# Memory attention with the turned maxima placed behind a look at two heads

**Trace summary.** The page is one execution under the profiler, slowest core; times in us unless marked ns, Lnnn a source line. Parts: engine busy times, 40 slices in busy tenths (PEclk is TensorE's granted clock), DMA queues, the critical chain, the costliest instruction groups (busy, mean ns, idle before and its releaser), DMA issues. The chain is left out here.

```text
span 4780.8 us, 75879 instructions
## 1 busy us (share of the span) xinstructions
PE 3821.7 (80%) x28979; PEld 2194.7 (46%) x28979; DVE 3405.9 (71%) x5269; ACT 2397.6 (50%) x3237; POOL 1424.3 (30%) x1078
## 2 busy tenths in 40 slices
PE   5740887999999999999983748849985858888873
PEld 3630445666666666666652424424433422222222
DVE  5478665778777877878784247667755658888868
ACT  2120224666666666666661125526662437776772
POOL 0000432666666666666673340000000000000000
PEclk6565898999999999999996769969996869999996
DMA  0010840000000000000002163145521342332300
GB/s 20 1 55 0 182 129 28 1 15 15 1 15 1 15 1 15 1 15 1 1 1 89 54 165 50 24 81 83 84 36 34 83 83 46 51 47 49 51 2 9
DMA packets 155463, 194.79 MB, mean 41 GB/s; under 512 B 23685, under 2 KB 117502, under 8 KB 154468
## 3 DMA queue, kind: packets, MB, share of 16 engines
q1 hardware_dynamic: 144068, 167.17, 17.5%
q0 software_dynamic: 9856, 22.67, 1.8%
q10 hardware_dynamic: 1184, 0.12, 0.0%
HBM read 145.03 MB, written 42.42 MB: 39 GB/s over the span
## 5 line engine op out<-in xcount | busy, mean ns | idle before, releaser
L3127 POOL TENSOR_TENSOR arena<-arena 128x512 f32<-128x512 f32 (+1 forms) x768 | 1133.0, 1477 | 630.1 <-ACT arena L3081 575.9
L2574 ACT ACTIVATE arena<-ps 128x1024 f32<-128x1024 f32 (+1 forms) x688 | 703.1, 1023 | 329.4 <-PE ps L2499 319.0
L2592 DVE TENSOR_REDUCE arena<-ps 128x2 f32<-128x826 f32 (+1 forms) x576 | 564.9, 981 | 183.4 <-PE ps L2445 175.1
L3143 DVE TENSOR_TENSOR arena<-arena 128x1024 f32<-128x1024 f32 (+1 forms) x448 | 653.1, 1497 | 34.9 <-ACT arena L3110 34.9
L3165 DVE TENSOR_TENSOR arena<-ps,arena 128x512 f32<-128x512 f32 (+1 forms) x768 | 530.3, 691 | 109.1 <-ACT arena L3075 75.6
L2445 PE MATMUL ps<-arena 48*128 48x413 bf16 (+3 forms) x1920 | 436.5, 334 | 132.2 <-DVE arena L2592 64.3
L3075 ACT ACTIVATE arena<-ps 128x1024 f32<-128x1024 f32 (+1 forms) x448 | 410.4, 960 | 200.6 <-PE ps L3003 194.2
L3081 ACT ACTIVATE arena<-arena 128x1024 f32<-128x1024 f32 (+1 forms) x448 | 425.0, 992 | 60.4 <-DVE arena L3143 57.9
L2518 PE MATMUL ps<-arena 128*9 128x256 f32 (+2 forms) x5504 | 436.1, 389 | 10.2 <-ACT arena L2562 7.4
L3003 PE MATMUL ps<-arena 64*128 64x256 f32 (+1 forms) x3328 | 427.4, 391 | 5.8 <-ACT arena L3097 1.3
L3017 PE MATMUL ps<-arena 128*64 128x256 f32 (+1 forms) x3328 | 411.1, 387 | 6.5 <-ACT arena L3081 6.5
(11 more groups left out here) (661 smaller groups left out, 5341.3 us busy)
## 6 DMA issues: line engine op xcount, KB each, us to landing
arena<-ctx_parts SPq DMA_DIRECT2D x96, 200.1 KB
arena<-ctx_parts SPq DMA_DIRECT2D x192, 100.1 KB
arena<-fs_rows SPq DMA_DIRECT2D x128, 128.0 KB, 7.2
arena<-in_ctx_feat SPq DMA_DIRECT2D x8, 1601.0 KB, 6.4
arena<-in_ctx SPq DMA_DIRECT2D x16, 768.0 KB
arena<-diff_att_stack SPq DMA_DIRECT2D x60, 192.0 KB, 6.6
ctx_parts<-arena SPq DMA_DIRECT2D x24, 400.2 KB, 7.7
arena<-in_ctx_feat SPq DMA_DIRECT2D x8, 800.5 KB, 9.4
```

The lines of the kernel that those rows point to most:

```text
L2574: act.activation(self.prob[0:rows, u % 3, :], self.ps[0:rows, 2 * (u % 2):2 * (u % 2) + 2, :].rearrange("p n c -> p (n c)"), ACT.Exp).then ...
L2592: ins = dve.tensor_reduce(dst[:, :, j // 2], self.ps[:, 4:6, 0:hi - lo], AX.X, ALU.max)
L3127: pool.tensor_tensor(acc[0:rows, u % 2, :], before, sc[0:rows, u % 2, t, :], ALU.add).then_inc(added, 1)
L3143: dve.tensor_tensor(e, e, mb[0:rows, u % 2, None, :].to_broadcast([rows, n, 2 * S]), ALU.subtract).then_inc(sub_done, 1)
```

**Timings so far.**

| what | us |
| --- | --- |
| median of 3 runs | 4791.35 |
| lowest and highest | 4788.69, 4794.55 |
| the profiled execution | 4782.92 |
| its span in the profile | 4780.8 |

**Task.**

```python
def _L2_xattn_ref(memory, query, seq_mask, b):
    H = 8; depth = 128 // H
    Q = _split_heads(query, H) * depth ** (-0.5)
    k_mem, v_mem = jnp.split(memory, 2, axis=2)
    K = _split_heads(k_mem, H)
    V = _split_heads(v_mem, H)
    logits = jnp.einsum('bhqd,bhkd->bhqk', Q, K) + b[0]
    mask = seq_mask.astype(jnp.float32)[:, None, None, :]
    logits = logits + -1e+30 * (1.0 - mask)
    weights = jax.nn.softmax(logits, axis=-1)
    out = jnp.einsum('bhqk,bhkd->bhqd', weights, V)
    ...
# memory (8, 1601, 256), query (8, 256, 128), seq_mask (8, 1601)
x = _layernorm(x + _L2_xattn_ref(ctx_2048, x, mask_BxS2_ik0, L2_xattn_b), axis=-1)
```

**Patch.** The places of turns and backs are counted in looks instead of steps for `lanes` 1. A turn is issued directly behind look 30 (even, two heads), which stands behind the scores of the next step and ahead of its values product, and ScalarE fetches the maxima in that next step, behind its exponential. A back is issued directly behind look 64 of those counted from 24g, and VectorE's `dve_out` directly behind its reduction of it. What would fall past the last look (turn of group 15, back of group 14) stays where it was, as does everything for `lanes` 2.

```diff
--- before.py
+++ after.py
@@ -2346,6 +2346,15 @@
                  "bank_clear", "dve_own")
         self.sem = {n: st.sem(n) for n in names}
         self.ident_h = st.sb("ident_h", [P, P], BF16)
+        total = self.groups * self.looks
+        pair_from = lambda n: n + n % 2 if lanes == 1 else total
+        turn_look = {g: pair_from(self.looks_by(2 * self.turn_step(g) + 2)) for g in range(1, self.groups)}
+        back_look = {g: pair_from(self.looks_by(2 * self.back_step(g) + 1)) for g in range(self.groups - 1)}
+        self.turn_at = {n: g for g, n in turn_look.items() if n < total}
+        self.back_at = {n: g for g, n in back_look.items() if n < total}
+        self.rows_at = {self.look_step(n): g for n, g in self.turn_at.items()}
+        self.late_turns = {self.turn_step(g): g for g, n in turn_look.items() if n >= total}
+        self.late_backs = {self.back_step(g): g for g, n in back_look.items() if n >= total}
 
     def base(self, h):
         return 64 * (h % 2) if self.lanes == 2 else 0
@@ -2368,6 +2377,14 @@
     def turn_step(self, g):
 
         return g * self.steps - self.lead * self.steps // self.looks + 2
+
+    def look_step(self, n):
+
+        return next(u for u in range(self.groups * self.steps) if self.looks_by(2 * u + 2) > n)
+
+    def back_step(self, g):
+
+        return (g + 1) * self.steps + 2
 
 
     def run_pool(self, pool, spans):
@@ -2522,27 +2539,32 @@
 
     def run_pe(self, pe):
         total = self.groups * self.steps
-        turns = {self.turn_step(g): g for g in range(1, self.groups)}
-        backs = {(g + 1) * self.steps + 2: g for g in range(self.groups - 1)}
         self.turned = self.backed = 0
         pe.wait_ge(self.sem["ones_loaded"], 4 * 2 * 16)
+
+        def look(n):
+            self.pe_look(pe, n)
+            if n in self.turn_at:
+                self.pe_turn_max(pe, self.turn_at[n])
+            if n in self.back_at:
+                self.pe_back(pe, self.back_at[n])
         for n in range(self.looks):
-            self.pe_look(pe, n)
+            look(n)
         self.pe_turn_max(pe, 0)
         for n in range(self.looks, self.looks_by(0)):
-            self.pe_look(pe, n)
+            look(n)
         for u in range(total):
             self.pe_scores(pe, u)
             for n in range(self.looks_by(2 * u), self.looks_by(2 * u + 1)):
-                self.pe_look(pe, n)
+                look(n)
             if u:
                 self.pe_values(pe, u - 1)
             for n in range(self.looks_by(2 * u + 1), self.looks_by(2 * u + 2)):
-                self.pe_look(pe, n)
-            if u in turns:
-                self.pe_turn_max(pe, turns[u])
-            if u in backs:
-                self.pe_back(pe, backs[u])
+                look(n)
+            if u in self.late_turns:
+                self.pe_turn_max(pe, self.late_turns[u])
+            if u in self.late_backs:
+                self.pe_back(pe, self.late_backs[u])
         self.pe_values(pe, total - 1)
         self.pe_back(pe, self.groups - 1)
 
@@ -2575,8 +2596,10 @@
                 "p n c -> p (n c)"), ACT.Exp).then_inc(s["exp_done"], 1)
             if u and u % self.steps == 0:
                 self.act_take(act, u // self.steps - 1)
-            if u in turns:
-                self.act_rows(act, turns[u])
+            if u in self.rows_at:
+                self.act_rows(act, self.rows_at[u])
+            if u in self.late_turns:
+                self.act_rows(act, self.late_turns[u])
         self.act_take(act, self.groups - 1)
 
 
@@ -2633,19 +2656,20 @@
         dve.memset(self.ps[:, 6, :], 0.0).then_inc(s["bank_clear"], 1)
         dve.wait_ge(s["bank_clear"], 1)
         total = self.groups * self.steps
-        backs = {(g + 1) * self.steps + 2: g for g in range(self.groups - 1)}
 
         def look(n):
             self.dve_look(dve, n)
             if n % self.looks == self.looks - 1:
                 self.dve_split(dve, link, n // self.looks)
+            if n in self.back_at:
+                self.dve_out(dve, link, self.back_at[n])
         for n in range(self.looks_by(0)):
             look(n)
         for u in range(total):
             for n in range(self.looks_by(2 * u), self.looks_by(2 * u + 2)):
                 look(n)
-            if u in backs:
-                self.dve_out(dve, link, backs[u])
+            if u in self.late_backs:
+                self.dve_out(dve, link, self.late_backs[u])
         self.dve_out(dve, link, self.groups - 1)
```

**Effect.** Change in run time: -0.28%.

The change made the kernel 0.28% faster: 4772.11 us median of 7 runs (4765.28 to 4779.07) against 4782.96 us for the kernel before in 7 runs (4777.66 to 4794.55), ratio 0.9972, 95% interval [0.9958, 0.9985]. The profiled execution took 4765.28 us, its span 4763.5 us. The two medians alone lie 10.9 us or 0.23% apart. The three runs of the kernel before that were known when the prediction was made are the three slowest of its seven; its other four have a median of 4780.24 us, 8.1 us above the median after the change.

A forecast was written before the change was run, and what follows sets the result against it. The prediction took TensorE's queue to bound the memory attention. 14 moved turns at 0.44 us each gave 6 us, with nothing lost to the transfer: 4786 us, range 4777 to 4796, with chance 0.79 of staying within 0.2%.

The forecast's parts named there:

- the late fetch: Memory attention: ScalarE's fetch of the maxima stands behind this step's exponential, so the next bank-7 look starts at 3311.98.
- TensorE's queue bounds the time in this stage: Memory attention: looks, scores and values follow with little idle time, and one's wait is passed on to all that follow.
- A turn costs 1.03 us before: Memory attention before the change: scores start 1.19 us after the left-over look with a turn, 0.16 us without.
- 0.44 us of it are won: Next bank-7 look comes at 3311.98 instead of 3312.42, saving 0.44 us of the 1.03 us per turn.
- handing on: After ScalarE's fetch: some 0.06 us before the next bank-7 look, within the 2.00 us counted from the scores.
- What is left of the price: Next bank-7 look still waits for ScalarE's fetch behind the exponential; 0.44 us remain of the 1.03 us.
- 14 turns move: Of 15 turns behind the first, 14 move, the last falling past the last look; together 6 us.
- the results keep their places: Memory attention: the returned results stay where they were despite the change; no size was given.
- the transfer of the fetched rows takes over 3.4 us: Between sent rows and the next group's scores: 4.31 us before, 3.4 us after; a longer transfer loses part of 6 us.
- the sign could turn: If the transfer of the fetched rows needs a full 4.3 us, the change makes the kernel slower.
- the slower rival: Transfer needs all 4.31 us, so the next group starts 0.45 us later at 14 turns: 6 us slower, 4797 us; no separate chance.
- the two rivals: Transfer needing all 4.31 us, 4797 us; ScalarE's fetch not waited for, some 0.9 us gained a turn, 4779 us; no separate chances.

**Why the prediction missed, though its mechanism held.**

The main cause of the measured outcome, 0.28% faster, is a shorter memory attention: 423.1 us on average in three profiles of the changed kernel against 432.0 us in three with the turns in their old places, 8.9 us. Of these, 14 x (22.40 - 21.87) = 7.4 us come from TensorE no longer standing idle for 0.71 us at each turn of the maxima, less what the late fetch takes back.

- **TensorE's queue bounds the time in this stage, and what one of its instructions waits is passed on.** Right. With the turn alone moved and ScalarE's fetch left in its old step a group took 21.45 us instead of 22.40 us: 0.95 us of the 1.03 us at which the prediction had priced a turn.
- **A turn costs 1.03 us before; 0.44 us of it are won.** The right form, a term mis-sized. A group became 0.53 us shorter. The prediction had put the end of the late fetch 2.10 us behind look 29, the left-over look (1.02 us for the exponential and 0.27 us for the fetch, end to end). It ended 1.97 us behind it (3299.05 to 3301.02): ScalarE starts the fetch 0.92 us after the start of the exponential, not 1.02 us, and it lasts 0.25 us. The prediction's 0.06 us for handing on stood in no row; the look came 0.10 us after the fetch. The two errors leave 0.09 us a turn, and over 14 turns the gain is 7.4 us, not 6 us.
- **What is left of the price is the fetch behind the exponential.** Right: moving the fetch alone made a group 22.90 us, 0.50 us longer; putting it back beside the moved turn made it 0.42 us shorter. With it put back the kernel took 4762.93 us, ratio 0.9969, where the same comparison gave the whole change 4768.3 us, ratio 0.9985. The fetch's half of the change is a loss.
- **14 turns move; the results keep their places.** Right. With the results' half alone the kernel had the same order of instructions as with nothing moved, and the ratio was 1.0.
- **If the transfer of the fetched rows takes over 3.4 us, part of the gain goes; the sign could turn.** It did not happen: the next group's scores started 3.33 us after the rows were sent off and waited for nothing. The prediction slipped here: by its own sum the rows leave 0.53 us later, not 0.45 us, which leaves the transfer 3.34 us and puts the slower rival at 4799 us, not 4797 us. Either time lies outside the stated range.
- **4786 us, within 0.2%, range 4777 to 4796.** This step failed: the point from which the sum was counted, and a sum that held the turns alone. It was counted from 4791.35 us, the median of three runs, where the kernel before stood at 4782.96 us once seven were taken: 8.4 us of the 13.9 us between the forecast and the measured 4772.11 us. In later comparisons the same kernel had medians of 4777.04, 4772.16 and 4768.67 us. Another 0.8 us is rounding: 4791.35 less 14 x 0.44 is 4785.2 us. The other 4.7 us are gain that the sum lacked: 1.3 us of the turns, 1.5 us of the rest of the stage, and some 2 us that stay open. The ends of the range lie within 2 us of the two rivals' times, 4779 and 4797 us, so the range left nothing for the start to move.
- **The missing part inside the stage.** 8.9 us is 1.5 us more than the turns. The prediction looked at undisturbed groups of 22.40 us and passed by one of 23.6 us in the same trace. In such groups one of the small VectorE operations that split the maxima took 1.33 to 1.46 us in place of 0.17 us, as it started while GpSimd was copying values. The three profiles of kernels with turns and fetches in their old places had one, two and two such groups (the kernel with turns 8 to 14 moved had three, all in its unmoved half), and no group with a moved turn or fetch had one in any profile. At 1.2 to 1.3 us each they are worth 2 us on average, which covers the missing part; the three profiles of the changed kernel scatter by 1.1 us besides.
- **The part that stays open.** The three comparisons of the changed kernel gave 0.9972, 0.9985 and 0.9968, on average 0.9975 or 12 us; the medians lay 10.9, 8.7 and 12.9 us apart. The stage explains 8.9 us. The first comparison holds the three early and slowest runs of the kernel before; without these its medians are 8.1 us apart, and the average of the three falls from 10.8 to 9.9 us. In every profile of the changed kernel, and of the two with half of the turns moved, TensorE's clock rose earlier in the expert stage, which ran ahead of the changed one in 178.4 us to 180.2 us and not 185.8 us; in none of the five others. No instruction of that stage was changed. Two timings speak against a gain from it. The kernel with the first seven turns moved had the earlier clock and was timed at 1.0001, where 5.6 us from the clock and 3.7 us from its turns would be 0.9980. And the kernel with the fetch put back, without the earlier clock, was timed 5.4 us faster than the whole change. The third comparison, with medians 12.9 us apart, speaks for it. Whether the earlier clock belongs to these programs or fell so by chance, and how much of it the timed runs hold, isn't settled.

**What to carry to other kernels.**

When an instruction must wait for another engine's result in an in-order queue, put work of the same queue between the two that needs neither: here scores and a two-head look filled a wait of 0.71 us, 14 times. Then look at each consumer that was moved along with it, as its new place has a price of its own; here the fetch belonged ahead of the exponential. That ScalarE has time to spare is no argument where TensorE's next look into the same bank waits for the fetch. For a change worth tenths of a per cent, compare marks inside the profile as well as whole times: the group's length was the same to 0.01 us in three profiles, while whole runs of one kernel scattered by 20 us and more. And take the start of a sum from as many runs as its range needs: the median of the kernel before fell from 4791 to 4783 us when three runs became seven.

**What the runs showed of the hardware.**

**A small VectorE operation waits out a GpSimd copy that is already running.** The split of the maxima is a chain of four VectorE operations on 8 values per partition (L2612 to L2615 in the kernel before, L2635 to L2638 in the others). Timeline of the kernel before in the group of 23.6 us:

```profile
3260.02 1.71 POOL L2393 COPY arena<-arena 128x1536 f32<-128x1536 f32 x2 [48.27 <-DMA arena<-in_ctx]
3260.14 1.37 DVE L2615 TENSOR_TENSOR arena<-arena 128x8 bf16<-128x8 f32 x1
```

The kernel with nothing moved, in two of its groups:

```profile
3303.18 1.71 POOL L2410 COPY arena<-arena 128x1536 f32<-128x1536 f32 x2 [42.39 <-DMA arena<-in_ctx]
3303.23 1.44 DVE L2636 TENSOR_TENSOR arena<-arena 128x8 f32<-128x8 f32 x1
...
3394.28 1.71 POOL L2410 COPY arena<-arena 128x1536 f32<-128x1536 f32 x2 [42.78 <-DMA arena<-in_ctx]
3394.35 1.43 DVE L2637 CAST arena<-arena 128x8 bf16<-128x8 f32 x1
```

Each of these operations takes 0.17 us by itself. The ten profiles have eight such delays. In all eight the operation started 0.02 to 0.16 us after the copy and ended 1.48 to 1.50 us after the copy's start; the first of the two copies lasts 1.47 us. A group with such a delay is 1.2 to 1.3 us longer. In the kernel after, the same pair just passes by:

```profile
3295.36 0.17 DVE L2638 TENSOR_TENSOR arena<-arena 128x8 bf16<-128x8 f32 x1
3295.48 1.47 POOL L2410 COPY arena<-arena 128x1536 f32<-128x1536 f32 x1 [41.17 <-DMA arena<-in_ctx]
3295.57 0.90 DVE L2615 TENSOR_REDUCE arena<-ps 128x2 f32<-128x712 f32 x1
```

The reduction out of PSUM runs through the copy unharmed in 0.90 us. The Trainium skill, "GPSIMD Engine Reference", section 1 (Specifications), says that GpSimd's way into SBUF is shared with VectorE, and that it contends with VectorE's instructions that have two SBUF inputs or run in a performance mode of two ports. These rows agree as far as they go: six of the eight delayed operations are subtractions with two inputs in SBUF, and the reduction has none there. The other two are casts with one input in SBUF, as at 3394.35; no run here shows in which mode they ran.

The copy starts when a load lands that is issued behind the sending of the rows, 16.5 to 18.4 us after ScalarE's fetch in the ten profiles. The last operation of the split starts 17.4 us after the fetch where turn and fetch are in their old places (3242.71 to 3260.14), and 16.5 us after it in each kernel with the turn, the fetch or both moved (3278.90 to 3295.36 in the kernel after). So there the last operation of the split has begun when the copy comes, at the closest in the same hundredth of a microsecond (3472.22 in the second profile of the change). This order was read from the traces and not tried by itself.

**The clock of one stretch can rise early or late.** TensorE resumed work at 2631.38 to 2633.97 us in all ten profiles. The granted clock was 0.50 (1.2 GHz) throughout 2620 to 2650 us in five profiles, and 0.61 to 0.68 on average, so at its higher level (2.4 GHz) for part of it, in five others. In the profiles that was worth 5.6 to 7.4 us in a stage that all eight kernels share.
